# Centred tiles in the first job, three jobs turned through DRAM, two jobs counted by stairs

### What does this kernel compute?

```python
def _layernorm(x, axis=-1, eps=1e-05):
    m = jnp.mean(x, axis=axis, keepdims=True)
    v = jnp.var(x, axis=axis, keepdims=True)
    return (x - m) / jnp.sqrt(v + eps)

# ffn(x)
h = jnp.square(jax.nn.relu(jnp.einsum('bsd,fd->bsf', x, W_fc)))
y = jnp.einsum('bsf,df->bsd', h, W_proj)
def step(mem, _):
    reset = spike_fn(mem - THRESHOLD)               # (u > 0) as a float, THRESHOLD = 1.0
    mem_new = BETA * mem + y - reset * THRESHOLD    # BETA = 0.9
    return mem_new, spike_fn(mem_new - THRESHOLD)
_, spks = jax.lax.scan(step, zeros, None, length=5)
ffn = jnp.sum(spks, axis=0) / 5

# attn(x), h = _layer_norm(x, gamma, beta)
keys, values = h @ Wk.T + bk, h @ Wv.T + bv
keys_weight = jnp.exp((keys @ Wka.T + bka) / jnp.sqrt(d_model))
keys_weight = keys_weight / jnp.cumsum(keys_weight, axis=1)
attn = jnp.cumsum(keys_weight * keys, axis=1) * values

x = x + 0.5 * ffn(_layernorm(x)); x = x + attn(x); x = x + 0.5 * ffn(_layernorm(x))
```

### What was edited?

- First job: its tiles are centred on VectorE (x minus mean) and not scaled; since relu squared has degree two, y is multiplied by 1/(variance + eps) per token after the contraction, into a tile of its own (two instructions on VectorE). The contraction of this job goes to two banks, and the weights of the first layer are turned behind the first two tiles in two halves; all four turns of the projection weights stand after the first two half expansions.
- Jobs 4, 5, 6 (fifth to seventh): normed tiles are stored to DRAM, read back as 32x32 blocks by four DMAs, turned block by block on VectorE. High part on ScalarE, low part on GpSimd. TensorE makes no transposes for them.
- Jobs 2 and 3 count by stairs: three passes, two additions.
- Job 1: chunks 0 and 2 squared on VectorE (before, chunk 0).
- Statistics of jobs 3 to 6 are moved to other places of VectorE's order, one or two steps earlier.
- `x_att` shares its tiles with `x_first`, `x_out` with `x_second`.

```diff
+DMA_TURNED = (4, 5, 6)
+EARLY_PAIRS = (2, 3)
+EARLY_NORMALISE = {0: (4,), 1: (5,), 2: (6,)}
...
+SECOND_DVE_SQUARES = (0, 2)
...
-        self.by_pairs = i >= len(FF_JOBS) - 2
+        self.by_pairs = i >= len(FF_JOBS) - 2 or i in EARLY_PAIRS
...
+            def turn_by_dma(j):
+                i, k, rows, columns = j.index, j.norm, S // BLOCK, D // BLOCK
+                sp.wait_ge(normed_made[k], NT * (j.norm_turn + 1))
+                sp.dma_start(scratch[i].rearrange("(t p) d -> p t d", p=P), normed[k][:]).then_inc(normed_stored[k], 16)
+                if j.norm_turn:
+                    sp.wait_ge(blocks_turned[k], j.norm_turn)
+                sp.wait_ge(normed_stored[k], 16 * (j.norm_turn + 1))
+                source = scratch[i].rearrange("(i r) (j c) -> j r i c", r=BLOCK, c=BLOCK)
+                for c in range(columns):
+                    sp.dma_start(blocks[k][c * BLOCK:(c + 1) * BLOCK, :].rearrange("r (i c) -> r i c", i=rows),
+                                 source[c]).then_inc(blocks_loaded[k], 16)
...
+            def ff_pool_lo(j):
+                pool.wait_ge(blocks_turned[j.norm], j.norm_turn + 1)
+                pool.wait_ge(hi_made[j.lane], j.turn + 1)
+                pool.wait_ge(hidden_made[j.lane], NC * j.turn)
+                nc.gpsimd.tensor_tensor(in_lo[j.lane][:], turned_x[j.norm][:], in_hi[j.lane][:].bitcast(F32),
+                                        ALU.subtract).then_inc(lo_made[j.lane], 1)
...
             def first_hi(j):
                 act.wait_ge(first_turned, 1)
                 nc.scalar.activation(in_hi[j.lane][:, 0:HALF], work[j.lane][:, 0:HALF],
                                      ACT.Copy).then_inc(first_hi_made, 1)
-                nc.scalar.activation(flat(fc_hi)[:, P:FF], hidden[2][:, P:FF], ACT.Copy).then_inc(fc_hi_made, 1)
+                fc_half_hi(0)
                 act.wait_ge(turned[j.lane], 1)
                 nc.scalar.activation(in_hi[j.lane][:, HALF:S], first_second_half[:, HALF:S],
                                      ACT.Copy).then_inc(hi_made[j.lane], 1)
+                fc_half_hi(1)
...
+                if j.dma_turned:
+                    act.wait_ge(blocks_turned[j.norm], j.norm_turn + 1)
+                    act.wait_ge(hidden_made[j.lane], NC * j.turn)
+                    nc.scalar.activation(in_hi[j.lane][:], turned_x[j.norm][:], ACT.Copy).then_inc(hi_made[j.lane], 1)
+                    return
...
+            def first_centre(j, half):
+                for t in range(half * HALF_TILES, (half + 1) * HALF_TILES):
+                    dve.wait_ge(moments_made[j.lane], t + 1)
+                    nc.vector.tensor_scalar(normed[j.lane][:, t, :], x_of[j.layer][j.batch][:, t, :],
+                                            moments[j.lane][:, t, 0:1], None,
+                                            ALU.subtract).then_inc(normed_made[j.lane], 1)
...
+                nc.vector.tensor_tensor(scaled, y, first_inverse[:, tiles].unsqueeze(2).to_broadcast([P, HALF_TILES, P]),
+                                        ALU.mult).then_inc(first_scaled, 1)
...
+            def turn_blocks(j):
+                dve.wait_ge(blocks_loaded[j.norm], 16 * (D // BLOCK) * (j.norm_turn + 1))
+                if j.norm_turn:
+                    last = FeedForward(DMA_TURNED[DMA_TURNED.index(j.index) - len(DMA_LANES)])
+                    dve.wait_ge(lo_made[last.lane], last.turn + 1)
+                nc.vector.transpose(turned_x[j.norm][:], blocks[j.norm][:]).then_inc(blocks_turned[j.norm], 1)
...
-                        first_layer_norm(j, 0)
-                        fc_split_ident()
-                        first_layer_norm(j, 1)
-                        first_normalise(j, 0)
-                        first_fc_low_part()
-                        first_normalise(j, 1)
-                        first_half_lo(j)
-                        other_fc_low_parts()
-                    else:
+                        first_moments(j, 0)
+                        first_centre(j, 0)
+                        first_moments(j, 1)
+                        first_centre(j, 1)
+                        first_half_lo(j)
+                        fc_low_part(0)
+                    elif not j.dma_turned and j.index != 3:
                         ff_layer_stats(j)
                 if i == ATT_STEP[0]:
+                    ff_layer_stats(FeedForward(6))
                     first_attention_normalise()
...
+                if i == ATT_STEP[0]:
+                    ff_layer_args(FeedForward(6))
+                if i == 1:
+                    ff_layer_norm(FeedForward(4))
...
+                for j in feed_forward(i - 1):
+                    if j.index == 0:
+                        first_scale(j, 0)
+                        first_scale(j, 1)
+                        ff_layer_norm(FeedForward(3))
...
+                if i == 2:
+                    ff_layer_norm(FeedForward(5))
...
+                for j in feed_forward(i + 2):
+                    if j.dma_turned:
+                        turn_blocks(j)
...
             def ff_turn(j):
-                if j.turn:
+                if j.dma_turned:
+                    return
...
+                        turn_fc_half(0)
+                        turn_fc_half(1)
+                last.then_inc(turned[j.norm], 1)
...
             def first_expansions(j):
+                for _ in range(WARM_UP_TURN):
+                    nc.tensor.transpose(hidden[0][:, 0:P], ident[:], ident[:])
                 pe.wait_ge(first_hi_made, 1)
-                pe.wait_ge(first_fc_ready, 1)
+                pe.wait_ge(fc_ready, 1)
                 pe.wait_ge(first_lo_made, 1)
                 first_expand_half(j, 0, 0)
-                pe.wait_ge(fc_ready, 1)
                 first_expand_half(j, 1, 0)
-                turn_proj(range(NC // 2, NC))
+                turn_proj()
```

More of the change, by code:

```diff
@@ L71, in __init__ @@
             self.pool_squares, self.dve_squares, self.act_squares = (LAST_SQUARES[e] for e in ("pool", "dve", "act"))
-        self.by_pairs = i >= len(FF_JOBS) - 2
+        self.by_pairs = i >= len(FF_JOBS) - 2 or i in EARLY_PAIRS
+        self.dma_turned = i in DMA_TURNED
+        self.norm, self.norm_turn = self.lane, sum(k not in DMA_TURNED for k in range(self.lane, i, 2))
+        if self.dma_turned:
+            of_dma = DMA_TURNED.index(i)
+            self.norm, self.norm_turn = DMA_LANES[of_dma % 2], of_dma // 2
         self.is_late = i in LATE_STEP
@@ L256, in macaron_kernel @@
         exp_bias = sb("exp_bias", [P, 1])
-        x_of = {k: [sb(f"x_{k}_{b}", [P, NT, P]) for b in range(NB)] for k in ("first", "att", "second", "out")}
+        x_of = {k: [sb(f"x_{k}_{b}", [P, NT, P]) for b in range(NB)] for k in ("first", "second")}
+        x_of["att"], x_of["out"] = x_of["first"], x_of["second"]
         NEXT = {"first": "att", "second": "out"}
@@ L268, in macaron_kernel @@
         normed = {k: sb(f"normed_{k}", [P, NT, P]) for k in KINDS}
+        assert S % BLOCK == 0 and D % BLOCK == 0
+        blocks = {k: sb(f"blocks_{k}", [P, S]) for k in DMA_LANES}
+        turned_x = {k: sb(f"turned_x_{k}", [P, S]) for k in DMA_LANES}
+        scratch = {i: nc.dram_tensor(f"scratch{i}", (S, D), F32) for i in DMA_TURNED}
         in_hi = [sb(f"in_hi{l}", [P, S], F32R) for l in LANES]
@@ L335, in macaron_kernel, with norms, fc_half, fc_half_turned @@
         pooled_made, attended_made, attended_turned = sem("pooled_made"), sem("attended_made"), sem("attended_turned")
+        normed_stored = {k: sem(f"normed_stored_{k}") for k in DMA_LANES}
+        blocks_loaded = {k: sem(f"blocks_loaded_{k}") for k in DMA_LANES}
+        blocks_turned = {k: sem(f"blocks_turned_{k}") for k in DMA_LANES}
         def flat(tile):
             return tile[:].rearrange("p t d -> p (t d)")
+        def norms(kind, turn):
+            return turn if kind == 0 else turn + 1
+        def fc_half(tile, half):
+            return flat(tile)[:, half * FF // 2:(half + 1) * FF // 2]
+        def fc_half_turned(half):
+            return (hidden[2] if half else first_fc_turned)[:, half * FF // 2:(half + 1) * FF // 2]
+        def first_y(half):
+            return (share_bank if half else work[0])[:, half * HALF:(half + 1) * HALF]
         def wait_relu(engine, j, c):
@@ L395, in _ @@
                 sp.dma_start(x_of["first"][b][:], x_tiles[b]).then_inc(x_loaded[b], 16)
+            def turn_by_dma(j):
[9 more added lines that the diff above has]
+                                 source[c]).then_inc(blocks_loaded[k], 16)
+            for i in DMA_TURNED:
+                turn_by_dma(FeedForward(i))
             def store(j):
@@ L489, in _ @@
                 for j in feed_forward(i + 2):
-                    ff_normalise(j)
+                    if not j.dma_turned:
+                        ff_normalise(j)
+                for k in EARLY_NORMALISE.get(i, ()):
+                    ff_normalise(FeedForward(k))
+                for j in feed_forward(i + 2):
+                    if j.dma_turned:
```

(69 more changed lines are left out.)

109 lines of the change are left out of this document (56 added, 53 removed).

### What does the profiler show before the change?

How to read it: one execution, slowest core, us unless ns; L and a number is a source line. 1 busy time by engine, 2 the same in 40 slices (tenths; PEclk the granted TensorE clock), 3 DMA queues, 4 the chain that set the end, 5 groups by cost and what they waited for, 6 DMA issues and landing times.

```text
span 146.7 us, 3000 instructions
## 1 busy us (share of the span) xinstructions
PE 141.4 (96%) x945; PEld 127.1 (87%) x945; DVE 129.5 (88%) x442; ACT 128.4 (88%) x255; POOL 93.7 (64%) x137
## 2 busy tenths in 40 slices
PE   7999999999999999999999999999999999999990
PEld 7789898989889899897988989889989898989890
DVE  2886378999699999999989999999989999978984
ACT  3367898999999998979999999899898997979781
POOL 1438226288798936994799899988943955371000
PEclk9999999999999999999999999999999999999999
DMA  4985000000000000000000000000000020240412
GB/s 137 260 213 160 4 2 0 0 0 7 0 0 2 2 4 0 0 0 0 4 0 2 0 0 4 0 2 0 0 4 0 9 65 12 64 124 19 143 58 85
DMA packets 10510, 5.09 MB, mean 35 GB/s; under 512 B 1152, under 2 KB 10496, under 8 KB 10496
## 3 DMA queue, kind: packets, MB, share of 16 engines
q1 hardware_dynamic: 9808, 4.53, 10.7%
q10 hardware_dynamic: 688, 0.39, 0.9%
HBM read 2.82 MB, written 2.10 MB: 34 GB/s over the span
## 4 chain that ended last, share of the span: by engine, by line
PE 65%; DVE 24%; ACT 6%; issue 4%; DVEq 0%
PE work L1067 25%; PE hidden L988 7%; PE hidden L992 7%; PE hidden L989 7%; PE work L1001 3%; DVE weight_sum L824 2%; PE hidden L1128 2%; DVE stats L638 2%; DVE pooled L848 2%; PE att_work L1098 2%; DVE x_att L818 2%; DVE stats_att L638 2%; DVE sign_sum L794 2%; ACT signs L553 2%; DVE attended L856 2%
## 5 line engine op out<-in xcount | busy, mean ns | idle before, releaser
L1067 PE MATMUL work<-proj_t,square 128*128 128x128 f32 x480 | 61.7, 276 | 0.0
L1067 PEld LDWEIGHTS work<-proj_t,square 128*128 128x128 f32 x480 | 59.1, 192 | 2.6 <-ACT square L529 0.3
L553 ACT ACTIVATE signs<-work 128x512 uint8<-128x512 f32 x63 | 35.6, 619 | 5.2 <-PE work L1067 5.2
L524 ACT ACTIVATE relu<-hidden 128x512 f32<-128x512 f32 x64 | 38.1, 626 | 0.0
L529 ACT ACTIVATE square<-relu 128x512 f32<-128x512 f32 x53 | 35.6, 671 | 0.3
L988 PE MATMUL hidden<-in_hi,fc_lo 128*128 128x512 f32 (+1 forms) x66 | 27.5, 417 | 0.2 <-DVE in_lo L705 0.2
L431 POOL TENSOR_TENSOR rstd<-var_eps,minus_half 128x4 f32<-128x4 f32 x15 | 15.3, 1023 | 16.7 <-DVE neg_mean L651 16.7
L992 PE MATMUL hidden<-in_lo,fc_hi 128*128 128x512 f32 (+1 forms) x66 | 25.7, 389 | 0.0
L989 PE MATMUL hidden<-in_hi,fc_hi 128*128 128x512 f32 (+1 forms) x66 | 25.4, 386 | 0.0
L437 POOL TENSOR_SCALAR normed<-x_second,neg_mean,rstd 128x128 f32<-128x128 f32 x32 | 16.6, 531 | 0.8
L477 POOL TENSOR_TENSOR guess_sum<-weight_sum,guess 128x512 f32<-128x512 f32 x8 | 10.2, 1275 | 9.9 <-ACT guess L579 9.8
(11 more groups left out here) (123 smaller groups left out, 259.5 us busy)
## 6 DMA issues: line engine op xcount, KB each, us to landing
x_first<-_attn_hidden_states_dram SPq DMA_DIRECT2D x7, 256.0 KB, 4.4
out_dram<-x_out SPq DMA_DIRECT2D x7, 256.0 KB, 2.2
out_dram<-x_out SPq DMA_DIRECT2D x4, 64.0 KB, 1.5
x_first<-_attn_hidden_states_dram ACTq DMA_DIRECT2D x1, 128.0 KB, 2.7
x_first<-_attn_hidden_states_dram SPq DMA_DIRECT2D x1, 128.0 KB, 2.5
fc_raw<-in_L_ffn_W_fc_dram SPq DMA_DIRECT2D x1, 128.0 KB, 2.8
fc_raw<-in_L_ffn_W_fc_dram ACTq DMA_DIRECT2D x1, 128.0 KB, 3.1
proj_raw<-in_L_ffn_W_proj_dram SPq DMA_DIRECT2D x1, 128.0 KB, 3.5
```

The source lines that it names most:

```text
L524: nc.scalar.activation(relu[j.lane][:, c, :], bank_of_hidden(j, c)[:], ACT.Relu).then_inc(relu_made[j.lane], 1)
L553: nc.scalar.activation(planes[:, k, :], work[j.lane][:], func, bias=bias, scale=scale).then_inc(signs_made[j.lane], 1)
L1067: last = nc.tensor.matmul(work[j.lane][:, tokens], square[j.lane][:, c, tokens], proj_t[:, c, :], start=(c == 0 and t == 0), stop=(c == NC ...
```

### How fast was the old version?

| | |
|---|---|
| median of 3 runs | 148.08 us (148.03 to 148.19) |
| profiled execution: its time / its span | 148.49 us / 146.7 us |
| TensorE busy | 141.4 us (96%) |
| VectorE busy | 129.5 us (88%) |
| ScalarE busy | 128.4 us (88%) |
| GpSimd busy | 93.7 us (64%) |
| chain that ended last: TensorE, VectorE, ScalarE | 65%, 24%, 6% |
| a low part on VectorE, 128x512 | 0.680 us, x15 |
| a sign pass on ScalarE, 128x512 | 0.619 us, x63 |
| an addition of two sign planes on VectorE | 0.308 us |
| an addition of a pair plane on VectorE (last but one job) | 0.69 us |
| layer norm statistics and arguments on VectorE, one job | 4 x 0.276 + 4 x 0.153, two reductions of about 0.15 us |

### What was predicted before the run?

The prediction took TensorE to bound the kernel, with VectorE close behind. From 148.1 us it took off 0.5 us for the head and 1.3 us for the transposes of jobs five to seven, giving 146.3 us, range 145.2 to 148.0.

### Did it help?

Run time went up by 1.5%.

The changed kernel takes 150.65 us (median of 8 runs, 150.23 to 150.89) beside 148.35 us for the kernel before in the same runs: a ratio of 1.0153, 95% interval 1.0135 to 1.017. It is 2.3 us slower, where 1.8 us less were forecast. The profiled execution took 150.52 us, its span is 148.7 us.

A forecast was written before the change was run, and what follows sets the result against it.

The forecast's parts named there:

- the head: Start of the kernel, first job: centred tiles take the power out of the chain, so the first expansion starts earlier; 0.5 us.
- twelve transposes: Jobs five to seven: each loses four TensorE transposes, 0.44 us a job on the chain, 1.3 us in all.
- What bounds the kernel: Whole kernel: TensorE bounds it, busy 10.00 of every 10 us between 40 and 60 us, with VectorE close behind.
- VectorE is relieved by some 2.5 us.: 40 to 60 us: VectorE loses two jobs' statistics and three low parts, gains three block transposes at 0.7 us.
- The rival: DRAM trip of the turned jobs lands late, in-order engines wait; two 1.5 us waits give 149.3 us; chance of slower 0.18.
- From there to the end everything is dense, so the gain is kept.: After jobs five to seven: no idle time to the end, so the gain of 0.5 and 1.3 us is kept.

### Why was the prediction wrong?

The forecast was 146.3 us: 0.5 us from the head, 1.3 us from twelve transposes that TensorE no longer makes. The kernel takes 150.65 us, 2.3 us more than before. The main cause is the turning of three jobs through DRAM with what it brings along: with these jobs turned on TensorE again and their layer norms and parts back in their old places, the rest of the change left as it is, the kernel took 148.26 us (ratio 0.9983, interval 0.996 to 1.0007).

- **What bounds the kernel.** The prediction read TensorE at 10.00 of 10 us from 40 to 60 us and took it as the bound, so that each job's four saved transposes were worth 0.44 us, a price read at 20.4 us. That step failed. VectorE was at 9.96 and 10.00 as well, and in the trace of the kernel before the chain that ended last runs over ScalarE from 30.3 to 38.5 us and over VectorE alone from there to 74.2 us; the twelve transposes, at 36.0, 45.7 and 55.6 us, are not on it. With 1.3 us less on TensorE the stretch between the first expansions of job 3 and job 7 became 1.0 us longer (37.19 for 36.16 us). With the same early layer norms and the transposes on TensorE it took 35.81 us, the shortest of all traces.
- **"VectorE is relieved by some 2.5 us."** This was the mis-sized term. The two jobs' statistics (1.4 us each as they overlap in the trace; the table's parts add up to 2.0) did leave the stretch, though only one job's stood between 40 and 60 us, and the block transposes cost 0.69 us each as estimated. But the low parts given to GpSimd relieved next to nothing: while GpSimd made one, a VectorE addition with two inputs in SBUF stood (1.58, 1.10 and 1.07 us in place of 0.69, 1.7 us in sum, against 2.0 us saved). With the low parts back on VectorE the kernel took 150.24 us, 0.4 us less. There two of three are longer too (1.05 and 1.03 us in place of 0.68), since they now read SBUF and not a PSUM bank. Over the whole span VectorE's busy time rose from 129.5 to 133.7 us; with the turning through DRAM taken out it was 131.0 us.
- **Where the early layer norms stand.** The prediction counted the moved statistics as relief later on and did not ask what they were put in front of. GpSimd took the power of the first attention job at 27.64 us, after job 5's normalising (26.50 us before), VectorE's normalising of it came at 28.68 in place of 27.78 us, and TensorE waited 0.83 us. With only this order changed, the stretch up to job 3 fell from 24.32 to 22.98 us, but 1.1 us came back behind it and the time fell only to 150.32 us. The blocks of job 5 then landed late, but that cost VectorE a wait of 0.40 us only. With the jobs turned on TensorE, where nothing has to land, the same swap won 1.55 us up to job 3 and lost 1.04 us behind it. What brings the loss back was not isolated.
- **The rival.** The prediction named late landings from DRAM, two waits of 1.5 us, as the way to a slower kernel, at 149.3 us. The direction was named, but the mechanism was another: in the changed kernel the trace shows no wait for a block. Such waits, of 0.40 to 1.55 us, appear only in the kernels where the first attention goes ahead.
- **The head.** Forecast 0.5 us, seen 0.95 us at the first expansion of the changed kernel's trace. The mechanism was right. Little reached the end: head, stairs, early statistics of job 3 and the second square of job 1 on VectorE together gave 0.2 us by the median of ten runs. In the trace of that kernel the first expansion stands at 6.02 us and the stretch to job 7 is 0.4 us longer than before; its span is 0.9 us shorter, but it is the fastest of the ten.
- **"From there to the end everything is dense, so the gain is kept."** From job 7 on this held, and it worked against the kernel: the two traces take 80.5 and 80.7 us from there, so every loss up to there was kept.

How the 2.5 us that these changes cost (by the ratios, 1.0153 against 0.9983) divide is shown only roughly. With the layer norms early and TensorE turning, the kernel took 149.35 us: by the ratios 1.9 us for the trip with its transposes and parts and 0.6 us for the early layer norms, each give or take some 0.5 us, by the traces 1.1 and 1.3 us. Within the trip's share no single part was found to carry it. Moving the block transposes behind the product of weight and key took TensorE's waits of 0.38 and 0.65 us away and left the stretch from job 0's first expansion to job 7's at 61.5 us. With the first attention ahead, the low parts on VectorE and the block transposes later, the stretch was 60.9 us and the time 150.34 us; with the high parts back in their old place as well, 60.8 us and 149.57 us, a fall in time that the stretch does not explain. That the rest is VectorE's three block transposes (2.1 us) and the standing of additions or low parts is an argument from their durations, and was not isolated.

### What carries over to other kernels?

A busy share of 100% on one engine says that work taken from it may pay, not that it will: where a second engine stands at 99%, see in the chain that ended last which of them it runs over at the very place of the saved work, and price the change on the engine that gets the work. Work that is moved early is put in front of something; read what that something was waiting for, above all on an engine that works in order. A detour that leaves a result in SBUF in place of PSUM changes what its reader collides with.

### What did the runs show of the hardware that was not expected?

- A VectorE addition with both inputs in SBUF and a GpSimd `tensor_tensor` did not run side by side here: 0.69 us became 1.58 us beside a 1.75 us low part, and GpSimd's product went from 1.29 to 1.74 us beside a VectorE low part. The second to come stood.
- TensorE began to turn the first layer's weights between 4.47 and 5.74 us in the ten traces of kernels with this head; in the latest it waited 0.78 us for their load, and the first expansion began between 5.99 and 7.16 us. This scatter is larger than the head's forecast gain.
- 256 KB in pieces of 128 bytes made no trouble as such in the changed kernel: the twelve loads of 64 KB landed 2.3 us after issue in the median, as did the three stores of 256 KB. The four issues of a job took the queue 1.9 us, but 3.1 us for job 5 in two of the kernels with the first attention ahead.
